# Attention and mixture-of-experts layer on one core: statistics of the x tiles moved within the step, and the first key chain split by batch behind products of zeros

## The diff under test

On VectorE, the statistics of tile 3 ahead move from behind the copy attT to a place ahead of it, right behind the maxima. At the beginning, the constants and masks come after the first statistics; keys of batch 0 go through their chain alone, and those of the other three in three parts (mean, fill, heads) behind the first three maxima, with the constants not needed at once. The value projection of batch 0 moves one step later. TensorE gets 12 products of zeros before the key products, 4 behind the first query and 6 behind the first score; the key products write other PSUM banks. The loads at the start change their order, the expert's load waits for the last key part, and GpSimd's pieces start later and go five in four steps.

```diff
             sp.dma_start(consts_s[:, 0:FIRST_CONSTS], consts[:, 0:FIRST_CONSTS]).then_inc(ld_query, 16)
-            load_x(1)
+            for i in range(1, UNROLL):
+                load_x(i)
             sp.dma_start(consts_s[:, FIRST_CONSTS:], consts[:, FIRST_CONSTS:]).then_inc(ld_const, 16)
-            load_x(2)
-            load_x(3)
             sp.dma_start(token_s[:], token_no).then_inc(ld_const, 16)
...
             sp.dma_start(out[cut(TOK, P), :], zero[:]).then_inc(st_zero, 16)
-            sp.wait_ge(dv_keys, 1)
-            sp.dma_start(raw[:], experts[0]).then_inc(ld_raw0, 16)
             def step(s, has, tile):
+                if tile(-2) == 0:
+                    sp.wait_ge(dv_keys, 2)
+                    sp.dma_start(raw[:], experts[0]).then_inc(ld_raw0, 16)
                 if has(-3):
...
                     deviation(mv2[:, (s + 1) % 2, :], po_eps2, po_pow2, po_dev2, tile(-3) + 1)
-                for n in range(tile(-1), tile(-1) + 1 + (tile(-1) == TILES - 2)):
-                    if 0 <= n < TILES and tile(-1) < TILES - 1:
-                        part = cut(n * PIECE, PIECE)
-                        if n == 0:
-                            po.wait_ge(ld_raw0, 16)
-                        po.tensor_copy(w_hi[0][:, part], raw[:, part]).then_inc(po_whi, 1)
-                        po.wait_ge(po_whi, n + 1)
-                        po.tensor_tensor(w_lo[0][:, part], raw[:, part], w_hi[0][:, part].bitcast(F32), ALU.subtract).then_inc(po_wlo, 1)
+                for n in range(pieces_until(tile(-1)), pieces_until(tile(0))):
+                    part = cut(n * PIECE, PIECE)
+                    if n == 0:
+                        po.wait_ge(ld_raw0, 16)
+                    po.tensor_copy(w_hi[0][:, part], raw[:, part]).then_inc(po_whi, 1)
+                    po.wait_ge(po_whi, n + 1)
+                    po.tensor_tensor(w_lo[0][:, part], raw[:, part], w_hi[0][:, part].bitcast(F32), ALU.subtract).then_inc(po_wlo, 1)
+            def pieces_until(i):
+                return min(TILES, max(0, (i - 4) * 5 // 4))
...
+            def fill_time(n):
+                for _ in range(n):
+                    mm(ps[:, S0 + 3, 0:P], zero[:, 0:P], zero[:, 0:P], start=True, stop=True)
+            pe.wait_ge(dv_zero, 1)
+            fill_time(12)
             pe.wait_ge(ld_keys, 32)
                 for k, kp in ((0, P), (1, DC - P)):
-                    last = mm(ps[:, h, 0:B * M], wk_s[0:kp, k, cut(h * P, P)], ctx_s[0:kp, k, :],
+                    last = mm(ps[:, S0 + h, 0:B * M], wk_s[0:kp, k, cut(h * P, P)], ctx_s[0:kp, k, :],
                               start=k == 0, stop=k == 1)
...
                     pe.wait_ge(dv_qt, tile(1) + 1)
-                    if tile(1) == 0:
-                        pe.wait_ge(dv_keys, 1)
+                    if tile(1) % (TILES // B) == 0:
+                        pe.wait_ge(dv_keys, min(2, batch(1) + 1))
                     if has(-2):
...
                     score(batch(1), (s + 1) % 2)
+                    if tile(1) == 0:
+                        fill_time(6)
                 if has(0):
...
                         pe.wait_ge(dv_minus, 1)
+                        pe.wait_ge(dv_masked, 2)
                     if has(-1):
...
                     if tile(2) == 0:
-                        pe.wait_ge(ld_values, 16)
-                        project_values(0)
+                        fill_time(4)
                 if has(-2):
...
                     last.then_inc(pe_wo, 1)
-                if has(1) and 0 < tile(1) < B:
-                    pe.wait_ge(ac_exp, 4 * tile(0) + 3)
+                if has(1) and tile(1) < B:
+                    if tile(1) == 0:
+                        pe.wait_ge(ld_values, 16)
+                    else:
+                        pe.wait_ge(ac_exp, 4 * tile(0) + 3)
                     project_values(tile(1))
...
         def _(ac):
-            for dst, src in ((mask_s[:], mask.rearrange("b k -> (b k)").unsqueeze(0).partition_broadcast(P)),
-                             (mask_k[0:M, :], mask_t)):
-                ac.dma_start(dst, src).then_inc(ld_mask, 16)
+            ac.dma_start(mask_s[:], mask.rearrange("b k -> (b k)").unsqueeze(0).partition_broadcast(P)).then_inc(ld_mask, 16)
             ac.dma_start(raw[:, cut(0, 2 * D)], ctx_w[:, cut(2 * B * M, 2 * D)]).then_inc(ld_keys, 16)
             ac.dma_start(context[:, 0:2 * B * M], ctx_w[:, 0:2 * B * M]).then_inc(ld_keys, 16)
+            ac.dma_start(mask_k[0:M, :], mask_t).then_inc(ld_mask_k, 16)
             ac.dma_start(context[:, 2 * B * M:], ctx_w[:, KEY_COLS:]).then_inc(ld_values, 16)
...
                 V.tensor_scalar(minus, bc(pick[:], 2, M), -1.0, None, ALU.mult).then_inc(dv_minus, 1)
+                link(V.tensor_reduce(parity[:], ident_s.rearrange("p (a e c) -> p e a c", e=2, c=HD), AX.XY, ALU.add))
+            def late_constants():
                 dv.wait_ge(ld_const, 32)
-                i = V.tensor_reduce(parity[:], head_s.rearrange("p (a e) -> p e a", e=2), AX.X, ALU.add)
-                link(i)
                 V.tensor_copy(upper_s[:], upper_f)
...
-                dv.wait_ge(ld_mask, 32)
-                V.tensor_copy(keep_k[0:M], mask_k[0:M])
+                dv.wait_ge(ld_mask, 16)
                 for h in range(KT):
...
                 link(V.tensor_scalar(none, some, -1.0, 1.0, ALU.mult, ALU.add))
+            def value_masks():
+                dv.wait_ge(ld_mask_k, 16)
+                link(V.tensor_copy(keep_k[0:M], mask_k[0:M]))
                 link(V.tensor_tensor(keep_v[0:M], keep_k[0:M], none[0:M], ALU.max))
-            def key_values():
+            def by_batch(ap, b, n):
+                return ap[:, :, cut(b * M, n * M)].rearrange("p k (b m) -> p k b m", m=M)
+            def mean_keys(b, n):
                 dv.wait_ge(pe_keys, 1)
-                by_batch = [a.rearrange("p k (b m) -> p (k b) m", b=B) for a in (keys_m, drop, fill)]
-                link(V.tensor_tensor(keys_m, ps[:, 0:KT, 0:B * M], keep, ALU.mult))
-                link(V.tensor_reduce(ksum.rearrange("p k b -> p (k b)"), by_batch[0], AX.X, ALU.add))
-                link(V.tensor_tensor(kmean, ksum, bc(rcount, 1, KT), ALU.mult))
-                link(V.tensor_tensor(by_batch[2], by_batch[1], bc(kmean.rearrange("p k b -> p (k b)"), 2, M), ALU.mult))
-                link(V.tensor_tensor(keys_m, keys_m, fill, ALU.add))
+                part = cut(b * M, n * M)
+                V.tensor_tensor(keys_m[:, :, part], ps[:, cut(S0, KT), part], keep[:, :, part], ALU.mult).then_inc(dv_masked, 1)
+                dv.wait_ge(dv_masked, 1 + (b > 0))
+                link(V.tensor_reduce(ksum[:, :, cut(b, n)], by_batch(keys_m, b, n), AX.X, ALU.add))
+                link(V.tensor_tensor(kmean[:, :, cut(b, n)], ksum[:, :, cut(b, n)], bc(rcount[:, cut(b, n)], 1, KT), ALU.mult))
+            def fill_keys(b, n):
+                part = cut(b * M, n * M)
+                for k in range(KT):
+                    i = V.tensor_tensor(by_batch(fill, b, n)[:, k], by_batch(drop, b, n)[:, k], bc(kmean[:, k, cut(b, n)], 2, M), ALU.mult)
+                link(i)
+                link(V.tensor_tensor(keys_m[:, :, part], keys_m[:, :, part], fill[:, :, part], ALU.add))
+            def part_heads(b, n):
                 for e in range(2):
-                    i = V.tensor_scalar(keys[:].rearrange("p b k (e m) -> p k b e m", e=2)[:, :, :, e, :],
-                                        keys_m.rearrange("p k (b m) -> p k b m", b=B), parity[:, e:e + 1], None, ALU.mult)
+                    i = V.tensor_scalar(keys[:, cut(b, n), :, cut(e * M, M)].rearrange("p b k m -> p k b m"), by_batch(keys_m, b, n), parity[:, e:e + 1], None, ALU.mult)
                 i.then_inc(dv_keys, 1)
...
                     maximum(tile(1) + 1)
+                    if tile(1) == 0:
+                        mean_keys(1, B - 1)
+                        late_constants()
+                    if tile(1) == 1:
+                        fill_keys(1, B - 1)
+                    if tile(1) == 2:
+                        part_heads(1, B - 1)
+                if has(3):
+                    n = tile(3) + 1
+                    dv.wait_ge(ld_xa[(s + 3) % UNROLL], uses(tile(3), (s + 3) % UNROLL, UNROLL) * 16)
+                    if has(1):
+                        dv.wait_ge(ac_xn, tile(1) + 1)
+                    norm_stats(xa[:, (s + 3) % UNROLL, :], stat1[:, (s + 1) % 2, :], mv1[:, (s + 1) % 2, :], dv_bn1, dv_ag1, n)
                 if has(-2):
...
                     V.tensor_copy(attT[:].rearrange("p k n -> p (k n)"), ps[:, banks(tile(0))[0], 0:D]).then_inc(dv_ont, 1)
-                if has(3):
-                    n = tile(3) + 1
-                    dv.wait_ge(ld_xa[(s + 3) % UNROLL], uses(tile(3), (s + 3) % UNROLL, UNROLL) * 16)
-                    if has(1):
-                        dv.wait_ge(ac_xn, tile(1) + 1)
```

(19 more changed lines are left out.)

## The computation

```python
# attention; xn = layernorm(x)
q = (xn @ Wq) per head; k = (context @ Wk) per head; v = (context @ Wv) per head
scores = where(context_mask, q @ k.T * 16 ** -0.5, -max_float)
x = x + (softmax(scores) @ v).reshape(B, N, 256) @ Wo
# feed forward; flat = layernorm(x).reshape(4096, 256)
out = (silu(flat @ shared_gate.T) * (flat @ shared_up.T)) @ shared_down.T
probs = softmax(flat @ router_w.T); best two, their weights normalised to a sum of 1
for e in range(7):
    out = out + combine[:, e:e + 1] * swiglu_e(flat)
return x + out
```

## Where the time went without the edit

| | |
|---|---|
| time, median of 3 (lowest to highest) | 1200.32 us (1198.01 to 1205.62) |
| the profiled execution's own time | 1202.05 us |
| its span in the trace | 1200.3 us |
| TensorE matmul busy | 1146.8 us (96%) |
| VectorE busy | 581.1 us (48%) |
| ScalarE busy | 455.1 us (38%) |
| GpSimd busy | 361.0 us (30%) |
| mean granted TensorE clock | 0.986 |

### Its profile

How to read it: one execution, slowest core, us unless ns; L and a number is a source line. 1 busy time by engine, 2 the same in 40 slices (tenths; PEclk the granted TensorE clock), 3 DMA queues, 4 the chain that set the end, 5 groups by cost and what they waited for, 6 DMA issues and landing times.

```text
span 1200.3 us, 29985 instructions
## 1 busy us (share of the span) xinstructions
PE 1146.8 (96%) x11602; PEld 1106.7 (92%) x11603; DVE 581.1 (48%) x1285; ACT 455.1 (38%) x810; POOL 361.0 (30%) x473
## 2 busy tenths in 40 slices
PE   5999999989999999999999999999999999999995
PEld 3788788779999999999999999999999999999995
DVE  5576667647443333354336354543445346433342
ACT  1567666644223223342224343423243224223221
POOL 1244444320577000013322323223223223223222
PEclk8999999999999999999999999999999999999998
DMA  5133333341523110114213332412114211112111
GB/s 206 50 99 103 95 103 95 103 172 54 148 38 53 53 49 30 52 36 140 35 22 80 93 107 52 125 33 35 25 27 136 26 31 31 28 29 35 22 31 18
DMA packets 66730, 81.00 MB, mean 67 GB/s; under 512 B 18137, under 2 KB 60633, under 8 KB 65625
## 3 DMA queue, kind: packets, MB, share of 16 engines
q1 hardware_dynamic: 48976, 41.13, 12.0%
q0 software_dynamic: 16160, 19.22, 10.1%
q10 hardware_dynamic: 1528, 19.75, 4.2%
HBM read 53.26 MB, written 27.03 MB: 67 GB/s over the span
## 4 chain that ended last, share of the span: by engine, by line
PE 86%; DVE 6%; issue 3%; DMA 2%; ACT 1%; POOL 0%; POOLq 0%; ACTq 0%; DVEq 0%
PE ps L688 48%; PE ps L674 24%; PE ps L535 2%; PE ps L519 2%; PE ps L511 2%; PE ps L554 2%; DVE stat L947 2%; PE ps L660 1%; DVE att L995 1%; DVE qT L1006 1%; PE ps L526 1%; PE ps L542 1%; DMA out_rows<-arena,rows_s 1%; DVE mv L950 1%; DMA routes<-in_ctx_w 1%
## 5 line engine op out<-in xcount | busy, mean ns | idle before, releaser
L688 PE MATMUL ps<-xT_hi,w_hi 128*128 128x256 f32 x1664 | 472.1, 284 | 2.1 <-DVE arena L1042 2.1
L688 PE MATMUL ps<-xT_hi,w_lo 128*128 128x256 f32 x1664 | 471.6, 283 | 0.0
L688 PE MATMUL ps<-xT_lo,w_hi 128*128 128x256 f32 x1664 | 471.6, 283 | 0.0
L805 ACT ACTIVATE arena<-ps 128x512 f32<-128x512 f32 x208 | 124.1, 597 | 537.3 <-PE ps L688 537.2
L688 PEld LDWEIGHTS ps<-xT_hi,w_hi 128*128 128x128 f32 x1664 | 320.2, 192 | 2.4 <-issue 2.2
L688 PEld LDWEIGHTS ps<-xT_lo,w_hi 128*128 128x128 f32 x1664 | 320.2, 192 | 0.1
L688 PEld LDWEIGHTS ps<-xT_hi,w_lo 128*128 128x128 f32 x1664 | 320.1, 192 | 0.0
L1042 DVE TENSOR_TENSOR arena<-arena,ps 128x512 f32<-128x512 f32 x208 | 142.8, 687 | 332.0 <-PE ps L688 328.4
L452 POOL DMA_INDIRECT out_rows<-arena,rows_s x74 | 121.3, 1639 | 432.2 <-DVE rows_s L1065 386.8
L674 PE MATMUL ps<-w_hi,hid_hi 128*128 128x256 f32 x832 | 240.5, 289 | 0.2 <-issue 0.2
L674 PE MATMUL ps<-w_lo,hid_hi 128*128 128x256 f32 x832 | 237.3, 285 | 0.0
(11 more groups left out here) (145 smaller groups left out, 1079.0 us busy)
## 6 DMA issues: line engine op xcount, KB each, us to landing
raw<-in_experts ACTq DMA_DIRECT2D x6, 3072.0 KB, 10.8
arena<-in_x SPq DMA_DIRECT2D x64, 128.0 KB, 3.3
raw<-in_experts SPq DMA_DIRECT2D x2, 3072.0 KB, 10.1
x_d<-x SPq DMA_DIRECT2D x32, 128.0 KB, 3.7
xn_d<-xn SPq DMA_DIRECT2D x32, 128.0 KB, 2.8
xT_d<-both_T SPq DMA_DIRECT2D x32, 128.0 KB, 2.1
arena<-xT_d SPq DMA_DIRECT2D x16, 256.0 KB
arena<-x_d SPq DMA_DIRECT2D x16, 256.0 KB, 2.9
```

What stands on the lines that cost most here:

```text
L688: i = mm(ps[:, bank, cut(f * BLK, BLK)], w[par][:, cut(o, P)], a[:, k, :], start=k == 0 and n == 0, stop=k == KT - 1 and n == 2)
L805: nc.scalar.activation(gate[:, p % 2, :], ps[:, GATE + p % 2, :], ACT.Silu).then_inc(b_silu[p], 1)
```

## Expected

The prediction took TensorE to pace the repeated steps, losing time nearly only to the query copy, and to be slowed by its clock at the beginning. Sum: 1200.3 - 9 - 3 = 1188 us, range 1183 to 1197.

## On the chip

The edit saved 0.6% of the run time.

The changed kernel took 1194.37 us (median, 1191.19 to 1198.03), the kernel before, beside it, 1200.64 us (1198.01 to 1206.40): a ratio of 0.994, with a 95% interval of 0.9926 to 0.9954. The profiled execution took 1193.05 us, with a span of 1191.3 us.

A forecast was written before the change was run, and what follows sets the result against it.

The forecast's parts named there:

- the term for the steps: Steady steps, about 50 to 230 us: most of TensorE's 9.5 us wait for the query copy goes, 8 to 9 us.
- the reason given for the beginning: Before the keys land: twelve products of zeros, if they raise the clock, give back 2 to 3 us on key products and query.
- The mechanism: Steady steps: statistics, some 0.75 us, fit VectorE's 0.9 us idle time ahead of attT; the query copy comes that much sooner.
- 3 us, between 0 and 6: Beginning: net gain from a raised clock, against about 2.5 us of moved VectorE work and ten more zero products.
- The slow stretch behind the first score: Beginning, granted clock 0.50 between 25 and 30 us: a raised clock gives back about 2 us more.
- The rival: Statistics delay attT; key parts and zeros push second and third score back 3 us: about 1203 us, no chance of its own.

## Review

### Why the prediction was right in its direction and range, and where its sum was too large

The forecast was 1188 us, from 9 us in the steady steps and 3 at the beginning; measured were 1194.4 against 1200.6 us, 6.3 us less. The sign and the main cause were right; the term for the steps was too large, and the reason given for the beginning failed. The time lies in the range of 1183 to 1197 us, but near its upper end, and the gain of 0.6% falls under "within 1%" (0.46), not under the outcome held likelier, over 1% (0.50).

**The main cause** is the move of the statistics ahead of the copy attT. Moved alone in the kernel before, they gave 1195.9 us against 1200.8, a ratio of 0.9962 (0.995 to 0.9974); put back in the changed kernel, they left it at 1198.6 against 1199.8, a ratio of 0.9992 (0.9979 to 1.0006). In the traces the time from the fourth score to the last is 182.9 us with the move, with the old beginning and the new, and 188.8 to 189.0 us without it: 5.9 to 6.1 us.

**The mechanism was as forecast.** The prediction said that the statistics, some 0.75 us, fit into the 0.9 us for which VectorE idles ahead of attT, and that the query copy then comes early enough. In the trace after, attT still waits for TensorE behind them (0.41 us in the step shown), and TensorE's wait for the copy fell from 9.5 us to 0.3.

**The term that was mis-sized is "8 to 9 us" for that wait; 5.9 came.** The rest went into a new wait. TensorE does the product with Wo, the score, then the transposed score, which writes the bank that VectorE's add of x has to empty of the Wo product first. While the score waited for the query copy, VectorE got ahead, and the add was over before the transposed score's turn. In the kernel before, the timeline of PE and DVE has it so:

```profile
122.01 0.41 DVE L971 TENSOR_TENSOR x<-ps,arena 128x256 f32<-128x256 f32 x1
...
122.15 0.81 PE L511 MATMUL ps<-keys,qT 32*128 32x154 f32 x16 [0.80 <-DVE qT L1006]
...
122.78 1.05 PE L519 MATMUL ps<-qT,keys 32*77 32x128 f32 x32
```

There the add starts 0.14 us ahead of the score, and the transposed score follows 0.63 us behind the score. In the kernel after:

```profile
122.14 0.81 PE L523 MATMUL ps<-keys,qT 32*128 32x154 f32 x16
...
122.35 0.43 DVE L1004 TENSOR_TENSOR x<-ps,arena 128x256 f32<-128x256 f32 x1 [0.33 <-PE ps L660]
...
122.92 1.06 PE L531 MATMUL ps<-qT,keys 32*77 32x128 f32 x29
```

The add starts 0.21 us behind the score, ends at 122.78, and the transposed score starts only at 122.92, 0.78 behind the score. Two runs of one execution each show in nearly all their ordinary steps that it is the add: made 0.07 us longer, it lengthened the step by 0.06 us; with the wait put off until the first product that writes the add's bank, and the products of the other banks ahead of that one, the step fell from 6.40 to 6.28 us and the time from the fourth score to the last from 182.9 to 180.0 us. Both together, 188.8 - 180.0 = 8.8 us, are what the prediction had counted. It followed the chain through the wait that it removed, but did not ask which other operation had been hiding in that wait.

**The beginning: "3 us, between 0 and 6" was 1 to 3 us in the timed runs, and its reason failed.** With the statistics put back, the new beginning is left, worth 1.0 us (ratio 0.9992); the changed kernel against the one with the statistics alone moved gives 2.6 us (0.994 against 0.9962). Neither is clear of noise. The step that failed is that twelve products of zeros raise the clock for key products and query and give back 2 to 3 us. They raise it, but not for these, as the timeline of PE in the profiled execution after shows:

```profile
1.25 4.90 PE L497 MATMUL ps<-att 128*128 128x128 f32 x24 [1.25 <-DVE att L907]
8.94 5.37 PE L504 MATMUL ps<-routes,raw 128*128 128x308 f32 x8 [2.80 <-DMA routes<-in_ctx_w]
```

TensorE idles for 2.8 us between zeros and keys, the granted clock is 0.50 from 9 to 14 us, and the key products take 5.37 us (5.36 before). In two other executions with the same twelve zeros the clock fell only during the key products, which took 4.14 and 4.60 us, but the query took some 2.07 us there too, as in the kernel before. With 24 zeros, which last until the keys have landed at about 9 us, the clock is up when they start, the key products take 2.67 us of the chain, and the first score starts at 14.74 us instead of 19.10; that kernel took 1186.8 us against 1200.8. With no zeros at all the ratio, 0.9942, is that of the changed kernel, 0.994: as they stand, they bring nothing that can be measured. The four behind the query even hold the first score (19.10 us, 18.04 without).

**The slow stretch behind the first score** was 2 us of that term. The third interval did fall from 8.73 to 5.82 us, but with the beginning unchanged a second execution (the statistics alone moved) had 7.16, and the changed kernel without zeros 5.76 there and 7.80 in the interval before. So part of the profile's 3.5 us up to the fourth score belongs to the one execution that was profiled. What the new beginning is worth there, apart from the moment at which the clock moves, stays open, and so does which of its parts brings it: the shorter key chain and the new order of the loads were not run alone.

**The rival** that the moved statistics delay attT, and that key parts and zeros push the scores back with the clock low, did not come about: the second interval grew by 0.5 us only (5.39 to 5.86).

### What to carry to other kernels

When a wait is taken off the engine that paces a loop, look for what ran inside that wait on other engines: the next wait is the first of those that the paced engine needs, and it is worth pricing before the gain is counted. Work that is only to keep TensorE's clock up has to last until the real work can start; idle time between the two took the clock away again here. And what a profile shows of the first microseconds, where the clock changes, should be seen in a second execution before it is put down to a change.

### What the runs showed that was not expected

The list of TensorE's waits showed nothing of the new wait in the steady steps, where its removal gave 2.9 us, and the windows had TensorE busy for 50.00 of 50 us while 0.12 us of each step could still be had. The only wait for the add that the list had, 1.2 us, stands behind the last score, and the kernel before has the same one; first the timeline of PE before, then after:

```profile
235.98 1.06 PE L519 MATMUL ps<-qT,keys 32*77 32x128 f32 x29 [1.15 <-DVE x L971]
```

```profile
226.58 1.06 PE L531 MATMUL ps<-qT,keys 32*77 32x128 f32 x29 [1.15 <-DVE x L1004]
```

It came into the list, which ends at 230 us, because the changed kernel is 9 us ahead there: a wait that is new to a window need not be new to the kernel. The Trainium skill, on "Perfetto Trace Analysis", section "Tensor Engine Instruction (MATMUL, LD_WEIGHTS)", says that the profile's end times of TensorE are a model and not observed; the busy time of 50.00 us beside the 2.9 us agrees. The distance of starts from step to step (6.53, 6.40, 6.28 us) was the measure that held.

In the kernel before, the windows up to 19 us give a granted clock of 1.00, yet the key products took 5.36 us, as they did at 0.50 after, and 2.67 us with 24 zeros, where the row says 1.00 too. So a row from before the clock's first recorded change in a trace did not tell its clock; the durations did.
